# A three-layer compressed interaction network with its dense tower: the SBUF tensors allocated in another order

### What does this kernel compute?

```python
e = jnp.stack([tbl_f[ids[:, f]] for f in range(39)], axis=1)      # 1024 x 39 x 16
x0 = xk = e
for W in (f0, f1, f2):                       # (39*39, 128), (128*39, 128), (128*39, 128)
    z = jnp.einsum('bfd,bgd->bfgd', x0, xk).reshape(b, f * g, d)
    xk = jnp.einsum('bpd,pm->bmd', z, W)
    outs.append(xk)
z = jnp.sum(jnp.concatenate(outs, axis=1), axis=-1)               # 1024 x 384
h = jnp.concatenate([z, dense_ctx], axis=1)
h = jnp.maximum(h @ W_top1 + b_top1, 0.0)
h = jnp.maximum(h @ W_top2 + b_top2, 0.0)
y = h @ W_top3
```

### What was edited?

The declarations of the SBUF tensors are put in another order, and a tensor `gap` of 32 bytes per partition, which nothing reads or writes, is added. No instruction, shape, type or wait differs. Sizes per partition: `eye` 512 bytes, `mask` 32, `W0` 3584, `W0h` and `W0l` 2048, `W1h`, `W1l` and `W2` 19968, `pairs_h` and `pairs_l` 8192, `x1h` and `x1l` 4096, `gram` 20480, `scaled` 40960.

```diff
-        eye = sb("eye", [128, 128])
-        mask = sb("mask", [128, SLOT_B])
-
-        W0 = sb("W0", [PAIR_ROWS, CHUNKS, CROSS])
-        W0h = sb("W0h", [PAIR_ROWS, SPLIT, CROSS], F32R)
-        W0l = sb("W0l", [PAIR_ROWS, SPLIT, CROSS], F32R)
-        W1h = sb("W1h", [128, FIELDS * CROSS], F32R)
-        W1l = sb("W1l", [128, FIELDS * CROSS], F32R)
-        W2 = sb("W2", [128, FIELDS, CROSS])
         BT1 = sb("BT1", [128, HID1 // 128])
         BT2 = sb("BT2", [128, HID2 // 128])
         WT3 = sb("WT3", [128, HID2 // 128])
-
-        all_ids = sb("all_ids", [128, TILES * GROUPS, TAKES], I32)
+        mask = sb("mask", [128, SLOT_B])
         base = sb("base", [128, TAKES], I32)
         idx = sb("idx", [128, GROUPS, TAKES], I32)
-        emb = sb("emb", [128, 2, TAKES, DIM])
-        rows = nc.dram_tensor("rows", (GROUPS, STORED_ROWS, GROUP_COLS), F32).ap()
-        x0r = sb("x0r", [128, 2, SLOTS_G, FIELDS + 1])
+        sb("gap", [128, 8])
+
+        W1h = sb("W1h", [128, FIELDS * CROSS], F32R)
+        W1l = sb("W1l", [128, FIELDS * CROSS], F32R)
+        x1h = sb("x1h", [128, 2, GROUP_COLS], F32R)
+        x1l = sb("x1l", [128, 2, GROUP_COLS], F32R)
+        W0h = sb("W0h", [PAIR_ROWS, SPLIT, CROSS], F32R)
+        W0l = sb("W0l", [PAIR_ROWS, SPLIT, CROSS], F32R)
         pairs_h = sb("pairs_h", [128, SPLIT, GROUP_COLS], F32R)
         pairs_l = sb("pairs_l", [128, SPLIT, GROUP_COLS], F32R)
-        x1h = sb("x1h", [128, 2, GROUP_COLS], F32R)
-        x1l = sb("x1l", [128, 2, GROUP_COLS], F32R)
-        scaled = sb("scaled", [128, 2, PAIRS, CROSS, 2])
+        W0 = sb("W0", [PAIR_ROWS, CHUNKS, CROSS])
+        eye = sb("eye", [128, 128])
+        W2 = sb("W2", [128, FIELDS, CROSS])
+        gram = sb("gram", [128, FIELDS + 1, TILE_B])
         x2 = sb("x2", [128, X2_RING, CROSS])
         spread = sb("spread", [128, SPREAD_RING, FIELDS + 1, SLOT_B])
-        gram = sb("gram", [128, FIELDS + 1, TILE_B])
+        scaled = sb("scaled", [128, 2, PAIRS, CROSS, 2])
         S = sb("S", [128, 3, BATCH])
+        all_ids = sb("all_ids", [128, TILES * GROUPS, TAKES], I32)
+        emb = sb("emb", [128, 2, TAKES, DIM])
+        x0r = sb("x0r", [128, 2, SLOTS_G, FIELDS + 1])
+        rows = nc.dram_tensor("rows", (GROUPS, STORED_ROWS, GROUP_COLS), F32).ap()
```

### What did one profiled run look like?

One profiled execution on the slowest core, in us unless ns is written; L12 is line 12 of the kernel. 1 busy time (PEld: TensorE's weight loads), 2 busy tenths in 40 slices (PEclk: granted clock), 3 DMA queues, 4 the chain that ended last, 5 costly groups with the idle time before them and its releaser, 6 DMA issues. The chain is left out here.

```text
span 1311.2 us, 21325 instructions
## 1 busy us (share of the span) xinstructions
PE 1269.5 (97%) x5748; PEld 998.1 (76%) x5748; DVE 1018.4 (78%) x769; ACT 1011.6 (77%) x3667; POOL 920.8 (70%) x962
## 2 busy tenths in 40 slices
PE   6889999999999999999999999999999999999988
PEld 6567777777787777877777777877778777877777
DVE  2568887788877887788877888788877888688991
ACT  1568887888868888688877888688887888778961
POOL 7688888588847887488875888488874888642200
PEclk9999999999999999999999999999999999999999
DMA  6515332123231222223221222212222232200100
GB/s 183 136 13 146 72 71 70 58 70 70 70 68 13 69 67 64 64 69 69 69 43 27 69 69 70 68 18 69 66 62 62 69 69 69 50 19 1 40 16 1
DMA packets 161932, 80.91 MB, mean 62 GB/s; under 512 B 139706, under 2 KB 146208, under 8 KB 161600
## 3 DMA queue, kind: packets, MB, share of 16 engines
q1 hardware_dynamic: 151460, 77.31, 22.5%
q0 software_dynamic: 10240, 2.58, 2.3%
q10 hardware_dynamic: 156, 0.24, 0.1%
HBM read 71.89 MB, written 8.20 MB: 61 GB/s over the span
## 5 line engine op out<-in xcount | busy, mean ns | idle before, releaser
L516 ACT ACTIVATE scaled<-ring,x0r 128x128 f32<-128x128 f32 x3456 | 959.7, 435 | 227.2 <-PE ring L811 213.2
L674 DVE TENSOR_REDUCE x<-scaled 128x64 f32<-128x2560 f32 x256 | 718.9, 2808 | 0.1
L807 PE MATMUL ring<-W1h,x1h 128*128 128x512 f32 (+1 forms) x1280 | 572.2, 447 | 18.2 <-DVE scaled L657 17.4
L811 PE MATMUL ring<-W1h,x1l 128*128 128x512 f32 (+1 forms) x1280 | 498.8, 390 | 0.0
L808 PE MATMUL ring<-W1l,x1h 128*128 128x512 f32 (+1 forms) x1280 | 498.2, 389 | 0.0
L657 DVE TENSOR_TENSOR scaled<-ring,x0r 128x512 f32<-128x512 f32 x384 | 262.1, 688 | 235.2 <-PE ring L811 231.1
L365 POOL DMA_INDIRECT emb<-in_tables,idx x320 | 310.3, 970 | 80.1 <-issue 76.2
L807 PEld LDWEIGHTS ring<-W1h,x1h 128*128 128x128 f32 x1280 | 241.2, 188 | 95.4 <-DVE scaled L657 29.6
L808 PEld LDWEIGHTS ring<-W1l,x1h 128*128 128x128 f32 x1280 | 241.9, 189 | 63.9 <-issue 20.9
L374 POOL TENSOR_TENSOR shifted<-shifted 117x512 f32<-117x512 f32 (+1 forms) x217 | 281.0, 1296 | 11.6 <-DMA shifted<-rows 10.3
L811 PEld LDWEIGHTS ring<-W1h,x1l 128*128 128x128 f32 x1280 | 240.6, 188 | 53.0 <-DVE x1l L637 0.4
(11 more groups left out here) (75 smaller groups left out, 456.2 us busy)
## 6 DMA issues: line engine op xcount, KB each, us to landing
shifted<-rows SPq DMA_DIRECT2D x64, 468.0 KB
shifted<-rows SPq DMA_DIRECT2D x32, 702.0 KB
shifted<-rows SPq DMA_DIRECT2D x93, 78.0 KB
rows<-emb SPq DMA_DIRECT2D x96, 72.0 KB
emb<-in_tables,idx POOLq DMA_INDIRECT x320
W<-in_w SPq DMA_DIRECT2D x2, 2496.0 KB, 13.0
WT_raw<-in_wt SPq DMA_DIRECT2D x1, 768.0 KB, 4.3
rows<-emb SPq DMA_DIRECT2D x32, 18.0 KB
```

The source lines that it names most:

```text
L516: last = nc.scalar.activation(scaled[:, i % 2, pair, :, j2], ring[u % RING][:, (f - a) * CROSS:(f - a + 1) * CROSS], ACT.Copy, scale=x0r[: ...
L674: nc.vector.tensor_reduce(x2[:, i % X2_RING, cols], scaled[:, i % 2, :, cols, :].rearrange("p q m j -> p m q j"), AX.XY, ALU.add).then_inc ...
L807: nc.tensor.matmul(dst, x1h[:, g % 2, c], W1h[:, w], start=True, stop=False)
L811: nc.tensor.matmul(dst, x1l[:, g % 2, c], W1h[:, w], start=False, stop=True).then_inc(unit_made, 1)
```

### How long did it take before?

| What | Before |
|---|---|
| Time, median of 3 runs | 1314.53 us (1313.37 to 1316.16) |
| The profiled execution: its own time, its span | 1313.01 us, 1311.2 us |
| TensorE matmuls (PE) | 1269.5 us busy, 97% |
| VectorE (DVE) | 1018.4 us busy, 78% |
| ScalarE (ACT) | 1011.6 us busy, 77% |
| GpSimd (POOL) | 920.8 us busy, 70% |
| Transfers | 62 GB/s in the mean |
| L807, L808, L811, the three split matmuls of a unit, 1280 each | mean of one 447, 389, 390 ns |
| L516, ScalarE scales one field, 3456 | mean of one 435 ns |
| L674, VectorE sums `scaled`, 256 | mean of one 2808 ns |

### Did it help?

Run time went down by 0.85%.

The changed kernel takes 1303.31 us (median of 6 runs, 1302.09 to 1306.43) against 1315.34 us before (6 runs on the same chip): a ratio of 0.9915, 95% interval 0.9899 to 0.9930. It is faster by 12 us; 51 were forecast.

What follows compares the result with a forecast made beforehand. The prediction took TensorE to bound the kernel where the change acts. Savings of 46, 3.8 and 5.0 us, about 55 us, less 5 us of added waits, left about 1264 us, between 1248 and 1317.

Steps and rivals of the forecast that it cites:

- TensorE sets the pace: Steady stretch: TensorE is busy 197.74 of 200 us; the edit only moves addresses, so only the rate of accesses can change.
- The extra cycle: Split matmuls: about one cycle more per 16 columns, or 64 bytes, taken as the price of tensors lying 32 bytes off.
- The extra is one cycle for 16 columns: Split matmuls: some 33 cycles at 512 columns and 20 at 384; removing 32 cycles saves 13.3 ns, about 55 us overall.
- Every split matmul gains: Forecast savings: 46 us from 3456 ring matmuls of 512 columns, 3.8 from 384 of 384 columns, 5.0 from 372 on pairs.
- The 372 on the pairs: Split matmuls on the pairs tensors, counted in the sum as gaining 5.0 us.
- ScalarE and VectorE make TensorE wait 5 us more: At the turns of the ring, engines already above 80% busy make TensorE wait more often; 5 us, an estimate.
- The other side: Split matmuls: extra cycle belongs to the format, nothing gained; collisions cost some 4 us, ending at 1319 us; chance of slower 0.11.

### Why the forecast had the direction right and the size wrong

The main cause of the 12 us: in the order before, the streamed weights start at 160 modulo 256 bytes and the held `x1` at 224; in the new order both start at 0, and split matmuls of 512 columns follow each other every 230.03 ns in place of 233.17, some 3,530 times: 11 us. The old order with nothing changed but two gaps that give `x1` the weights' place modulo 256 took 1306.12 us against 1315.75 on the same chip, 9.6 of the 12 us.

- *TensorE sets the pace and only the rate of its accesses can change.* Right. TensorE's busy time fell from 1269.5 to 1257.6 us; ScalarE's scaling (435 and 438 ns) and VectorE's sums (2808 and 2809) stayed.
- *The extra cycle comes from the offset of 32 bytes from a 64-byte boundary.* Wrong. With the whole new order moved by 32 bytes the kernel took 1303.34 us, as fast as without. With the weights moved 32 bytes off `x1`'s place it took 1313.13, with `x1` moved 32 bytes off the weights' place 1311.61. The distance between the operand that streams and the one that is held counts, modulo 256 bytes.
- *The extra is one cycle for 16 columns, 33 cycles at 512 and 20 at 384, and all of it goes: 13.3 ns each, 55 us in all.* This is the step that failed. It took a slope from two widths, both in unsettled runs at a distance that did not fit. At a fitting distance, settled, 512, 384 and 256 columns take 226.7, 173.3 and 120 ns: 13.3 ns above one column per cycle each time. That part does not grow with these widths, and at 512 columns it stays at every start that was tried. Only 233.3 - 226.7 = 6.6 ns could go, about 23 us for 3,530 matmuls of 512 columns. At 384 columns nothing could: a start 32 bytes off takes 173.5 ns, and in the kernel these matmuls went from 175.0 to 174.7 ns, 0.1 us where the forecast had 3.8.
- *Every split matmul gains.* Half of that is lost too: 3.1 ns were gained in the mean, not 6.6. A run reaches its best spacing only after a number of matmuls, up to nine here. In rows added behind the result, eight units unbroken took 5.48 us at a fitting distance against 5.61, but with float32 pieces between them 9.13 against 9.15; and with slots of ten units and nothing between them the unit of 384 columns alone puts the nine matmuls behind it back to 231 ns. The 372 on the pairs, 5.0 us in the forecast, gained nothing (231.4 and 232.6 ns): they come three at a time, and in the order before they streamed from 64 bytes behind the held operand, which in long rows takes 229.5 ns.
- *ScalarE and VectorE make TensorE wait 5 us more.* Right in kind: the wait for VectorE's scaling grew from 17.4 to 19.8 us, 2.4 us for a gain that is a fourth of the forecast one.
- *The other side, that the extra belongs to the split format.* Half right: 32 of the 48 cycles above 512 do not go away at any start that was tried.

The direction was partly luck: the prediction put both operands on multiples of 512 for another reason, and that gave them the same place modulo 256 too. That the reads of the two operands collide would be an explanation, but no run shows it: the runs show the dependence on the distance, not what does it, nor whether the held operand that counts is the one in use or the one loaded for the next matmul, as both lay alike in every run.

The Trainium skill, "TensorE: Matmul & The Clock Gate", section "Back-to-back issue gap", gives N / 2.4 + 2.5 ns for a matmul by itself, about 216 at 512 columns, and about 131 ns at 512 columns for a stream of loads and matmuls. The traces here agree with neither: with a load for each matmul, split matmuls of 512 columns settle at 226.7 ns at best and near 233 at most distances. The same page, under "Step-by-step: what each phase is for", says that TensorE has two independent read ports, one for the streamed operand and one for the held. In rows of 20 equal split matmuls the time depends on where the two lie to each other, 226.7 ns at one distance and 236.5 at another, which does not fit two reads that never touch.

### What carries over to other kernels?

Where split matmuls bound a kernel, look at the spacing of their starts in a long run and at the starts of the two operands modulo 256 bytes; two gaps were worth 0.6% here (ratio 0.9942), and a common multiple of 64 or 512 in itself nothing. Look at each width by itself: the distance cost time at 512 columns and next to none at 384. Before a sum multiplies a gain per instruction by its count, measure how much of the extra goes at the best setting, and whether the runs in the kernel are long enough to reach it. As much again lay in a wait that the profile already named: a gram matmul moved into it, in three groups of four, brought another 12 us (1291.53 us).

### What did the runs show of the hardware?

- Split matmuls have a memory: at a fitting distance the same instruction takes 224 to 241 ns by what ran before it and settles at 226.7. Of the distances tried, only 0 modulo 256 gave that. At 64 bytes, streamed behind held, the mean was 229.5; with the held one 64 behind the streamed, 233.5. At 384 and 256 columns a distance of 32 cost next to nothing (173.5 and 117 ns, against 173.3 and 120 at 0).
- Plain float32 of 512 columns took 429 ns for each of its two records at both starts that were tried, 0 and 32 bytes (1419.02 - 1410.43 = 8.59 us for 20): 1030 cycles for 1024, so it pays none of this.
- In the run with slots of ten units added behind the result, the granted clock fell to 0.50, the 1.2 GHz level, for a stretch. Before that TensorE had waited 0.8 us for ScalarE, then run 1.8 us of matmuls of one column and five split matmuls at the full clock:

```profile
1300.40:1303.30 2.90, 2.90 (x8) 2.29 (x7) 0.00 (x0) 0.00 (x0) 0.00 (x0) 0.50 0.00 0
```

There the split matmuls took (1302.51 - 1301.23)/3 = 427 ns, 512 cycles for 512 columns: at that level the 32 extra cycles are gone, so they are no fixed number of TensorE's cycles.
